# Attention of a decoder layer: another order of projection, latents and keys' spreading on three engines

### What is the reference?

```python
x = layernorm(x)
cq  = layernorm(x @ W_dq,  q_ln_w,  q_ln_b)      # 128 wide
ckv = layernorm(x @ W_dkv, kv_ln_w, kv_ln_b)     # 170 wide
Q, Qr = cq @ W_uq, rope(cq @ W_qr)               # 14 + 2 heads of 16
Kn, V = split(ckv @ W_ukv)
Kr    = rope(x @ W_kr)
attn  = softmax(causal(concat(Q, Qr) @ concat(Kn, Kr).T / 4))
x1    = x + (attn @ V) @ W_o.T
...
# cross-attention: scores, keys and values from layernorm(x1) and ctx_2048
x2    = x1 + (relu(xn @ wg) * groupnorm(A @ V)) @ wo
# experts: softmax gate, best two of 16, plus a shared expert
out   = x2 + experts(layernorm(x2))
```

### What does the change do?

On TensorE the latent projection of tile i+2 goes directly behind the scores (behind one softmax transpose and one weighing that follow them), and the latent transposes go ahead of the output projection. On VectorE the latents of tile i+2 are normalised ahead of the spreading of the keys of tile i+1 and evacuated directly behind it; the residual and its normalisation come next, and x's statistics last. In step 0 the second matmul of context keys follows the first, into another bank, and ScalarE's third set of exponentials goes ahead of a copy of context values.

```diff
+        ctx_key_bank = lambda g, h: bank[(6, 3)[h] if g else h]
...
# TensorE
             def qk_transpose(b):
                 pe.wait_ge(dve_queries, b + 1)
                 pe.wait_ge(act_keys_values, b + 1)
+                if b == 1:
+                    pe.wait_ge(act_ctx_keys, 4)
...
             def weigh_values(n):
-                    pe.wait_ge(dve_attn_normed, b) if b else pe.wait_ge(act_ctx_keys, 4)
+                    pe.wait_ge(dve_attn_normed, b) if b else pe.wait_ge(act_ctx_keys, 3)
...
             def ctx_keys(g, h):
                 if g:
-                    pe.wait_ge(act_ctx_keys, 3) if h else pe.wait_ge(dve_queries, 2)
-                mm(bank[6 if g else h][:]...
+                    pe.wait_ge(act_keys_values, 2) if h else pe.wait_ge(dve_queries, 2)
+                mm(ctx_key_bank(g, h)[:]...
...
                     weigh_values(n - 2)
                 if i == 0:
                     ctx_keys(1, 0)
+                    ctx_keys(1, 1)
+                if tiles(i + 2):
+                    front_project(i + 2)
                 if i == 1:
                     ctx_values(1, 1)
                 if tiles(i - 2):
                     cross_transpose(i - 2)
                 if tiles(i - 1):
                     weigh_values(n - 1)
                     rden_transpose(i - 1)
-                if tiles(i + 2):
-                    front_project(i + 2)
...
                 prob_transpose(n)
-                if i == 0:
-                    ctx_keys(1, 1)
                 if tiles(i + 1):
                     qk_transpose(i + 1)
                 prob_transpose(n + 1)
                 weigh_values(n)
+                if tiles(i + 2):
+                    latent_transpose(i + 2)
...
                     out_project(i - 1)
                 prob_transpose(n + 2)
                 weigh_values(n + 1)
-                if tiles(i + 2):
-                    latent_transpose(i + 2)
...
# ScalarE
             def ctx_keys_out(g, h):
-                copy(ck_s[...], bank[6 if g else h][:])
+                copy(ck_s[...], ctx_key_bank(g, h)[:])
...
                 exps(n + 1)
                 prT_out(n)
+                exps(n + 2)
                 if i == 0:
                     ctx_values_out(1, 0)
-                exps(n + 2)
                 prT_out(n + 1)
...
# VectorE
                 if tiles(i - 1):
                     out_normalize(i - 1)
+                if tiles(i + 2):
+                    latent_normalize(i + 2)
                 if tiles(i + 1):
                     qk_out(i + 1)
                 if tiles(i + 2):
-                    latent_normalize(i + 2)
+                    latents_out(i + 2)
                 if tiles(i - 1):
                     residual_attention(i - 1)
+                    x1_normalize(i - 1)
                 if tiles(i + 3):
                     x_variance(i + 3)
-                if tiles(i - 1):
-                    x1_normalize(i - 1)
-                if tiles(i + 2):
-                    latents_out(i + 2)
```

More of the change, by code:

```diff
@@ L602, in ctx_keys @@
                 if g:
-                    pe.wait_ge(act_ctx_keys, 3) if h else pe.wait_ge(dve_queries, 2)
-                mm(bank[6 if g else h][:].rearrange("p (j t) -> p j t", j=4), whm_s[:, h, :], cT[:, h, 4 * g:4 * g + 4, :],
+                    pe.wait_ge(act_keys_values, 2) if h else pe.wait_ge(dve_queries, 2)
+                mm(ctx_key_bank(g, h)[:].rearrange("p (j t) -> p j t", j=4), whm_s[:, h, :], cT[:, h, 4 * g:4 * g + 4, :],
                    start=True, stop=True).then_inc(pe_ctx_keys, 1)
@@ L1021, in ctx_keys_out @@
                 act.wait_ge(pe_ctx_keys, XH * g + h + 1)
-                copy(ck_s[:, h, 4 * g:4 * g + 4, :].rearrange("p j t -> p (j t)"), bank[6 if g else h][:]).then_inc(act_ctx_keys, 1)
+                copy(ck_s[:, h, 4 * g:4 * g + 4, :].rearrange("p j t -> p (j t)"), ctx_key_bank(g, h)[:]).then_inc(act_ctx_keys, 1)
             def ctx_values_out(g, j):
```

### Where does the old version spend its time?

How to read it: one execution, slowest core, us unless ns; L and a number is a source line. 1 busy time by engine, 2 the same in 40 slices (tenths; PEclk the granted TensorE clock), 3 DMA queues, 4 the chain that set the end, 5 groups by cost and what they waited for, 6 DMA issues and landing times.

```text
span 318.5 us, 4947 instructions
## 1 busy us (share of the span) xinstructions
PE 263.5 (83%) x1528; PEld 174.1 (55%) x1528; DVE 161.2 (51%) x484; ACT 118.5 (37%) x444; POOL 92.5 (29%) x108
## 2 busy tenths in 40 slices
PE   2996598787878787797878999889888999999971
PEld 1563355353545453565756876656556665566750
DVE  2646226474758475342379758833323333334346
ACT  2344619192829092858132461212121212222220
POOL 3101001111111011001037200475666666664500
PEclk9999969797999799799999999999999999999995
DMA  8999873000000052000000300032323223332167
GB/s 239 263 317 369 211 172 77 0 0 2 2 2 0 0 179 81 2 1 0 2 0 0 132 3 1 2 83 82 84 82 101 82 87 95 84 98 69 51 185 241
DMA packets 20435, 27.74 MB, mean 87 GB/s; under 512 B 2673, under 2 KB 17403, under 8 KB 20411
## 3 DMA queue, kind: packets, MB, share of 16 engines
q1 hardware_dynamic: 15387, 17.77, 19.1%
q0 software_dynamic: 2976, 8.13, 8.6%
q10 hardware_dynamic: 2047, 1.54, 1.5%
HBM read 21.27 MB, written 6.16 MB: 86 GB/s over the span
## 4 chain that ended last, share of the span: by engine, by line
PE 60%; DVE 14%; issue 9%; ACT 7%; DMA 4%; POOL 3%; SPq 1%; DVEq 0%; POOLq 0%; ACTq 0%
PE bank L857 12%; PE bank L850 7%; PE bank L501 5%; ACT pr_s L968 4%; PE bank L842 3%; PE bank L528 3%; PE bank L538 3%; PE bank L474 3%; PE bank L550 2%; PE bank L624 2%; PE bank L573 2%; DVE pr_s L1501 2%; PE bank L519 2%; PE bank L503 2%; DMA gu_s<-expert_out 2%
## 5 line engine op out<-in xcount | busy, mean ns | idle before, releaser
L958 ACT ACTIVATE prT<-bank 128x512 f32<-128x512 f32 (+1 forms) x63 | 32.8, 521 | 86.9 <-PE bank L842 59.8
L968 ACT ACTIVATE pr_s<-bank,mx 128x128 f32<-128x128 f32 x128 | 46.7, 422 | 0.0
L850 PE MATMUL bank<-gu_s,bxT 128*128 x124 | 41.9, 460 | 0.0
L1507 DVE COPY by<-bank 128x256 f32<-128x256 f32 x31 | 13.2, 424 | 52.8 <-PE bank L857 41.1
L449 POOL DMA_INDIRECT expert_out<-by,prT x31 | 30.6, 986 | 25.9 <-DVE by L1507 12.9
L444 POOL DMA_INDIRECT qx_s<-ffn_in,prT x31 | 30.2, 973 | 13.2 <-issue 9.6
L968 ACT ACTIVATION_READ_ACCUMULATOR pr_s<-bank,mx 128x1 f32 x128 | 33.7, 263 | 0.0
L538 PE MATMUL bank<-tab,pr_s 128*128 128x128 f32 x128 | 20.6, 284 | 15.5 <-ACT prT L958 13.8
L857 PE MATMUL bank<-dn_s,prT 88*128 x124 | 32.2, 384 | 0.0
L538 PEld LDWEIGHTS bank<-tab,pr_s 128*128 128x128 f32 x128 | 14.3, 143 | 24.1 <-ACT pr_s L968 17.2
L377 POOL TENSOR_TENSOR rs<-ve,halfpow 128x3 f32<-128x3 f32 (+1 forms) x8 | 6.5, 816 | 66.4 <-DVE ve L1237 61.7
(11 more groups left out here) (182 smaller groups left out, 474.6 us busy)
## 6 DMA issues: line engine op xcount, KB each, us to landing
gu_s<-in_w_gu SPq DMA_DIRECT2D x8, 704.0 KB, 9.0
dn_s<-in_w_dn SPq DMA_DIRECT2D x4, 704.0 KB
qx_s<-in_ctx_in SPq DMA_DIRECT2D x2, 512.0 KB, 9.8
ffn_in<-x_s SPq DMA_DIRECT2D x4, 256.0 KB, 2.5
cv_s<-expert_out SPq DMA_DIRECT2D x4, 256.0 KB, 3.5
gu_s<-expert_out SPq DMA_DIRECT2D x4, 256.0 KB, 5.7
out<-x_s ACTq DMA_DIRECT2D x8, 128.0 KB, 2.8
gu_s<-in_x_t SPq DMA_DIRECT2D x1, 768.0 KB, 12.6
```

The lines of the kernel that those rows point to most:

```text
L850: last = mm(bank[2 + par][:, 0:2 * I], bxT[:, par, k, :], gu_s[:, k, bass.ds(e, 1), :], start=k == 0, stop=k == KD - 1)
L958: copy = lambda o, i: nc.scalar.activation(o, i, ACT.Copy)
L968: last = nc.scalar.activation(pr_s[:, n % 2, h, :], score_bank(n)[:, h * T:(h + 1) * T], ACT.Exp, bias=mx[:, n % 4, h:h + 1], accum_out=de ...
L1507: V.tensor_copy(by[:, slot, :], bank[4 + par][:, 0:D]).then_inc(dve_expert_out, 1)
```

### What were the times without the change?

| | before |
|---|---|
| time, median of 3 runs | 322.54 us (317.99 to 324.99) |
| the profiled execution: time, span | 320.31 us, 318.5 us |
| its mean granted TensorE clock | 0.957 |
| TensorE matmuls busy | 263.5 us (83%) |
| VectorE busy | 161.2 us (51%) |
| ScalarE busy | 118.5 us (37%) |
| GpSimd busy | 92.5 us (29%) |
| chain that ended last: TensorE, VectorE, issue, ScalarE | 60%, 14%, 9%, 7% |

### Did it help?

New time over old: 0.9484, so faster.

The kernel took 305.93 us (median of 10 runs, 301.98 to 308.33) against 322.03 us before (10 runs). The ratio is 0.9484, with a 95% interval of 0.9426 to 0.9541. The ratio compares only executions in the faster of two states that the chip shows, and so is not the quotient of the medians: three of the ten after (308.25 to 308.33 us) were in the slower one. The profiled execution took 304.26 us, with a span of 302.4 us and a mean granted clock of 0.968.

What follows compares the result with a forecast made beforehand. It took a per-tile loop through three engines, closing on TensorE, as the bound: 1.27 us in six tiles (7.6 us), half a microsecond or less in the first tile, 0.5 us for clock; from 322.5 to 314 us, range 308 to 319.5.

Steps and rivals of the forecast that it cites:

- the loop would close on TensorE: Steady loop: evacuation ends near 88, keys and values start at 89.4 instead of 90.67, 1.27 us per tile, 7.6 us.
- the wait for the probabilities would grow: TensorE's 1.02 us wait at 85.20 stays and grows, as ScalarE gets the denominators' transpose about 0.45 us later.
- Less idle may also spare some half-clock passages: TensorE's clock: less idle avoids some passages where the query projection took 0.96 us against 0.49; counted as 0.5 us.
- about 16 us long: Length the forecast gave the pattern repeated per tile, a loop through three engines, in the stretch it read.
- The first step, "half a microsecond or less": First tile: what the change moves there was put at half a microsecond or less.
- The rival, that the longer wait for the probabilities would lower the clock in each tile (324 us): TensorE: 1.6 us lost per passage in up to six tiles eats the gain; 324 us; outcome within 2% given 0.32.

### Why was the prediction wrong: the waits were read rightly, the clock was sized at a fourteenth?

The kernel became 16.1 us faster (322.03 to 305.93 us), where 314 us and a range of 308 to 319.5 had been forecast. The main cause is the new order of the loop on TensorE and VectorE together: without the moves in the first step it alone took 306.39 us against 322.50. It works in two ways of similar size. It makes the step shorter at full clock, by 1.51 us in each of four steady steps (6.0 us), mostly by closing waits. And with these waits the half-clock passages, stretches in which TensorE's granted clock is at half (1.2 of 2.4 GHz), are gone from these steps and the one behind them, which the forecast hardly counted (6.9 us by the medians when TensorE's wait was only filled with other work). The two make 12.9 of the 16.1 us; what is left, in the first two steps and from one execution to another, the runs do not split.

- **That the loop would close on TensorE, with keys and values starting without a wait**: right. The wait of 1.69 us for the evacuated latents is gone. The forecast had 1.27 us per step; measured is 1.51, from 14.52 us per step at full clock to 13.01. The two long waits of a step, 2.71 us together, became one of 1.57, which is 1.14 us of it; the rest stands in shorter rows of matmuls that no longer follow a wait, such as keys and values with 1.78 us instead of 1.88.
- **That the wait for the probabilities would grow**: right. It went from 1.02 to 1.57 us, 0.55 us more where 0.45 was forecast for the later denominators' transpose, for which ScalarE now waits 0.34 us.
- **"Less idle may also spare some half-clock passages ... I count 0.5 us for that"**: this is the term that failed. With the order of before kept and TensorE's wait for the latents merely filled by seven repeated mask matmuls, the kernel took 315.63 us instead of 322.50: 6.9 us, some fourteen times the term, and 3.9 us, eight times, at the low end of the ratio's interval. In that kernel each steady step takes 14.52 us at a clock of 1.00, where the kernel before has 15.3 to 15.4 us at 0.94 or 0.95. The rows for this stood in the trace of before: a query projection of 0.96 us beside one of 0.49, and laps of 16.15, 14.52 and 16.16 us from one set of keys and values to the next. The forecast called the pattern "about 16 us long", which is a lap with a passage in it. At the 1.6 us per passage that it named as a danger, its 0.5 us is less than a third of one passage, where steps 1 to 6 of the kernel before held four.
- **The first step, "half a microsecond or less"**: right for the total, but not for a reason that was given, and wrong for the step. In the two profiles the step is 6.04 us shorter, 5.24 of it on top of the loop's order. With its moves alone the kernel took 317.96 us against 322.50, as ScalarE no longer waits 1.67 us for a matmul queued behind other work, and as the step's half-clock passage was gone. Yet on top of the loop's order the medians differ by 0.46 us (306.39 and 305.93) and the ratios by 0.002, well inside their intervals. In the profiles a part of the gain is offset by step 1, 1.06 us longer, and by all that follows step 6, 2.32 us longer, both at a lower mean clock. The second is not shown to come from the moves: kernels without them took as long there. That the total came out near the forecast is luck.
- **The rival, that the longer wait for the probabilities would lower the clock in each tile (324 us)**: it did not happen. With that wait at 1.57 us the clock is 1.00 in steps 2 to 6. A clock that falls in every tile did come with half of the change, but with another wait beside this one: with only TensorE's order turned, the kernel took 328.56 us against 322.50, and its profile, of the longest of five executions, has waits of 1.58 and 2.08 us in a step and a clock of 0.90.

That the two lists had to turn together was not said in the forecast. With only VectorE's order turned the kernel took 326.92 us against 322.23, as the output projection waits for the spread keys and the latent transposes stand behind it. By the ratios either half alone costs about 1.7% (1.0166 and 1.0175); both together, without the first step's moves, save 5% (0.9504).

What stays open: why the passages at half clock fall where they do. In the profile after there is one in step 1 and two from step 7 on, besides the end of the span; another execution may have them elsewhere. In the kernel before, the same wait of 1.69 us was followed by a passage in three of five steps.

### What carries over to other kernels?

Look for one matmul group that takes twice its usual time in some laps of a loop and price those laps as a gain of any change that fills or closes the wait ahead of them; repeating a harmless matmul in the wait measures that price by itself (here 6.9 us by the medians). When work is passed to and fro between in-order engines, move it in both lists or in neither: each half of this change made the kernel about 1.7% slower. And do not take a gain in an early stage for a gain of the kernel: here the first step was 5.2 us shorter in the profile, while the medians of the whole kernel differed by 0.5 us, within their noise. Compare the later stages over several runs before you name the reason; here all that follows step 6 differed by up to 3.4 us between profiles, in part between kernels that have the same order there.

### What did the runs show of the hardware?

In the steady steps the granted clock went with the waits of TensorE. By the profiles of five kernels:

- before: waits of 1.02 and 1.69 us per step, clock 0.94 to 0.95 (two half-clock passages in four steps);
- only TensorE's order turned: 1.58 and 2.08 us, clock 0.90 (in the longest of five executions);
- only VectorE's order turned: 1.02, 1.54 and 1.13 us, clock 0.90;
- after: one wait of 1.57 us, clock 1.00;
- before, with the second wait filled by repeated mask matmuls: 1.02 and 0.17 us, clock 1.00.

In a passage the query projection took 0.96 us instead of 0.49, which are the levels of 1.2 and 2.4 GHz. The Trainium skill, page "TensorE: Matmul & The Clock Gate", section "Loop structure matters more than you think", says that the loop nest decides whether matmuls stay warm, that is at the higher clock. The runs agree: the same matmuls in another order went from a clock of 0.94 or 0.95 to 1.00 in steps 2 to 5.

The waits of a step do not settle its clock by themselves. In step 0 the longest waits were 2.22 and 2.66 us in the kernel before, at a clock of 0.85; in the profile of the kernel with the filled wait, which leaves step 0 as it was, they were 2.23 and 2.66 us, at 1.00. No run here tells why.

A kernel with 35 matmuls more was 1.9% faster than one without them, by the ratio 0.9813, as they kept TensorE at work for all but 0.17 us of a wait of 1.69.
